# The end of a fused attention and convolution kernel: other places for the residual fetches, a product in place of DMA round trips, a last convolution that starts without halo copies

**Profiler page.** How to read it: one execution, slowest core, us unless ns; L and a number is a source line. 1 busy time by engine, 2 the same in 40 slices (tenths; PEclk the granted TensorE clock), 3 DMA queues, 4 the chain that set the end, 5 groups by cost and what they waited for, 6 DMA issues and landing times.

```text
span 3228.1 us, 86901 instructions
## 1 busy us (share of the span) xinstructions
PE 2784.7 (86%) x39132; PEld 1176.4 (36%) x39132; DVE 2328.3 (72%) x2057; ACT 2011.5 (62%) x2317; POOL 23.2 (1%) x67
## 2 busy tenths in 40 slices
PE   3654799989999899989998999989998989899934
PEld 2552333333333333333333333333333333333312
DVE  7978994989788995899598977899688940410324
ACT  1103976767767676766766775767777666667414
POOL 0000000000000000000000000000000000000000
PEclk8876899999999999999999999999999999999977
DMA  2103666577756766576647775676757556866566
GB/s 61 10 1 51 86 77 86 76 92 101 89 85 87 106 77 94 72 109 82 87 72 94 104 89 80 88 105 81 102 76 107 72 71 81 102 91 82 72 125 121
DMA packets 81495, 269.69 MB, mean 84 GB/s; under 512 B 64592, under 2 KB 65360, under 8 KB 69200
## 3 DMA queue, kind: packets, MB, share of 16 engines
q1 hardware_dynamic: 81104, 263.86, 60.0%
HBM read 23.01 MB, written 12.85 MB: 11 GB/s over the span
## 4 chain that ended last, share of the span: by engine, by line
PE 67%; DVE 14%; ACT 8%; issue 7%; SPq 1%; DMA 1%; POOL 0%; DVEq 0%; POOLq 0%; ACTq 0%
PE conv_banks L817 42%; PE conv_banks L831 19%; ACT pair L676 4%; ACT half L676 3%; DVE half L1009 2%; PE side_banks L778 2%; DVE pair L1009 1%; DVE score_max L1098 1%; PE stat_bank L788 1%; ACT scores L662 1%; PE conv_banks L906 1%; PE side_banks L744 1%; DVE pair L1095 1%; PE conv_banks L852 1%; DVE scores L1024 1%
## 5 line engine op out<-in xcount | busy, mean ns | idle before, releaser
L817 PE MATMUL conv_banks<-pair,w_cells 128*32 128x392 f32 x17664 | 1542.3, 498 | 43.6 <-issue 30.3
L676 ACT ACTIVATE pair<-conv_banks,b_cells 32x784 f32<-32x784 f32 x1316 | 1212.9, 922 | 566.9 <-PE conv_banks L831 500.2
L831 PE MATMUL conv_banks<-half,w_cells 64*32 64x392 f32 x18432 | 876.6, 507 | 141.7 <-ACT pair L676 61.4
L817 PEld LDWEIGHTS conv_banks<-pair,w_cells 128*32 128x32 f32 x17664 | 551.0, 109 | 978.8 <-issue 926.4
L676 ACT ACTIVATE half<-conv_banks,b_cells 32x392 f32<-32x392 f32 (+1 forms) x780 | 520.3, 667 | 198.3 <-PE conv_banks L831 126.6
L831 PEld LDWEIGHTS conv_banks<-half,w_cells 64*32 64x32 f32 x18432 | 336.8, 107 | 661.9 <-issue 614.4
L1009 DVE TENSOR_SCALAR half<-conv_banks,b_cells 32x392 f32<-32x392 f32 (+1 forms) x180 | 114.4, 636 | 326.5 <-PE conv_banks L831 168.3
L1009 DVE TENSOR_SCALAR pair<-conv_banks,b_cells 32x784 f32<-32x784 f32 x220 | 227.5, 1034 | 108.2 <-PE conv_banks L831 98.1
L1022 DVE TENSOR_TENSOR scores<-qkv 128x1792 f32<-128x1792 f32 x98 | 198.0, 2020 | 93.4 <-ACT qkv L657 93.2
L662 ACT ACTIVATE scores<-scores 128x1792 f32<-128x1792 f32 x104 | 176.7, 1699 | 100.7 <-DVE scores L1100 57.4
L1032 DVE TENSOR_REDUCE score_max<-scores 128x112 f32<-128x1792 f32 x98 | 198.0, 2020 | 9.5
(11 more groups left out here) (95 smaller groups left out, 1095.2 us busy)
## 6 DMA issues: line engine op xcount, KB each, us to landing
pair<-pair SPq DMA_DIRECT2D x384, 391.9 KB, 8.6
half<-half SPq DMA_DIRECT2D x352, 192.4 KB, 5.4
x_block<-in_x SPq DMA_DIRECT2D x64, 98.0 KB, 5.5
stream<-in_xs SPq DMA_DIRECT2D x8, 784.0 KB, 9.1
x_scratch<-stream SPq DMA_DIRECT2D x8, 784.0 KB, 7.5
pair<-x_scratch SPq DMA_DIRECT2D x8, 784.0 KB, 16.0
out_dram<-pair SPq DMA_DIRECT2D x32, 196.0 KB, 4.3
half<-half SPq DMA_DIRECT2D x176, 7.1 KB, 4.6
```

Of the source, the lines that this page charges most:

```text
L676: done = nc.scalar.activation(dst, src, ACT.Relu, bias=b_ap)
L817: done = nc.tensor.matmul(conv_ps[32 * q:32 * q + 32, n + b, 0:QN], w, P[row][:, QG * s + BG * (q // 2):QG * s + BG * (q // 2 + 1), BX * ( ...
L831: done = nc.tensor.matmul(conv_ps[32 * q:32 * q + 32, n + h, 0:QN], w_all[rows, at:at + 32], T[rows, QG * u + BG * (q // 2):QG * u + BG * ...
```

**Timings so far.**

- time, median of 3 runs: 3230.14 us (3226.65 to 3231.54)
- the profiled execution's own time: 3229.92 us
- its span: 3228.1 us
- PE busy: 2784.7 us (86% of the span)
- DVE busy: 2328.3 us (72%)
- ACT busy: 2011.5 us (62%)
- PE's granted clock, mean: 0.952 of full speed
- output written by line 583: 32 DMAs of 196.0 KB, median 4.3 us to landing
- fetches of line 517: 8 DMAs of 784.0 KB, median 16.0 us to landing

**Computes.**

```python
x = x + attention(gn(x))      # windows of 4 x 4, 16 heads
x = x + conv3x3(gn(x))        # 16 -> 16 channels
x = x + grid(gn(x))           # 4 columns x 4 rows of cells, each a 3x3 convolution with relu
x = x + L3(gn(x))

def L3(x, weight_int8, scale_weight, bias):
    scale_input = max(|x|) / 128              # one maximum over all 8 images
    x_q = round(clip(x / scale_input, -127, 127))
    return conv3x3(x_q, weight_int8) * (scale_input * scale_weight) + bias
```

**Modification.**

1. **Fetches.** SP_LAST now puts the fetch of image 0 ahead of unit 8's place in SP's walk, image 1 ahead of unit 10's, and images 2 to 6 ahead of unit 16's, which is behind the halo copy sent after unit 15. Each waits only for the cells that read the tile it overwrites. The last image goes no longer through DRAM: four DMAs of 196 KB copy it from X2 to XF[1]'s partitions 96 to 127.
2. **Extremes.** DVE multiplies an identity by amx, PE multiplies a matrix of ones by it, and DVE reduces the product from PSUM; the norm parameters are laid out by four DVE copies. The DMAs through DRAM go.
3. **First tiles without halo copies.** Tiles 0 to 6 use nine products on Q alone with six further weight blocks; w3 is 768 KB instead of 384 KB, and its conversion twice as wide. These tiles wait for Q's chunks only. The copies for the first half of t = 0 go. The four chunks of t = 1 are scaled and rounded after tiles 1, 3, 5 and 7 instead of before tile 0. POOL clears QH's borders earlier.
4. **Output.** It is stored as it lies in SBUF, (2, 128, 56 * 112), by six DMAs of all 128 partitions (4, 5, 5, 5, 5 and 4 tiles); the host puts it in order.

```diff
-SP_LAST = {NL - 4: [("last", 0)]}
+SP_LAST = {8: [("last", 0)], 10: [("last", 1)], NL - 2: [("last", 2)]}
...
-                    sp.wait_ge(conv_done, NS - 4)
-                    sp.sem_inc(sp_held, 1)
-                    sp.wait_ge(x3_stored, (B - 1) * 16)
-                    load_last(0, 0, 4)
-                    load_last(1, 4, B - 1)
+                    rows = 1 if d < 2 else 2
+                    sp.wait_ge(conv_done, unit_base(m) + 1 + max(
+                        k for k, (cell, _, _) in enumerate(units_in(m)) if cell[1] < rows))
+                    if d == 0:
+                        sp.sem_inc(sp_held, 1)
+                        sp.wait_ge(x3_stored, (B - 1) * 16)
+                    if d < 2:
+                        load_last(0, d, d + 1)
+                    else:
+                        load_last(0, 2, 4)
+                        load_last(1, 4, B - 1)
...
             sp.dma_start(w3f, w3).then_inc(w3_in, 16)
+            sp.wait_ge(added, B)
+            for q in range(NQ):
+                sp.dma_start(XF[1][96:128, q * QG * W:(q + 1) * QG * W],
+                             X2[32 * q:32 * q + 32].rearrange("p g w -> p (g w)")).then_inc(xf_in[1], 16)
...
+            def store_out(n):
+                first, end = OUT_PARTS[n]
+                t = first // 14
+                sp.wait_ge(summed, end)
+                at = slice(4 * (first - 14 * t) * W, 4 * (end - 14 * t) * W)
+                sp.dma_start(out[t][:, at], XF[t][:, at]).then_inc(out_stored, 16)
+            send_q(0, 1)
+            store_out(0)
+            send_q(1, 0)
+            store_out(1)
+            send_q(1, 1)
+            for n in range(2, len(OUT_PARTS)):
+                store_out(n)
...
 @block.gpsimd
-            pool.wait_ge(added, B)
+            pool.wait_ge(conv_done, NS - 2)
...
 @block.scalar
             for s in range(28):
                 act.wait_ge(conv3_done, s + 1)
                 ps = conv_ps[:, s % 4, 0:4 * W]
                 nc.scalar.activation(ps, ps, ACT.Identity, bias=swF[:, 1:2], scale=scF[:, 6:7]).then_inc(scaled, 1)
+                if s in SECOND_Q:
+                    if s == SECOND_Q[0]:
+                        act.wait_ge(xf_in[1], (3 + NQ) * 16)
+                    scale_in(1, SECOND_Q.index(s))
...
 @block.tensor
+            pe.wait_ge(amax_ready, 1)
+            nc.tensor.matmul(amax_ps, ones[:], amax_each, start=True, stop=True).then_inc(amax_shared, 1)
...
             for s in range(28):
                 t, g = s // 14, 4 * (s % 14)
-                if g % HG == 0:
+                alone = s < Q_ALONE
+                if alone:
+                    pe.wait_ge(q_ready, (g + 4) // 14 + 1)
+                elif g % HG == 0:
                     pe.wait_ge(q_halo[t][g // HG], 8 * 16)
                 if s >= 4:
                     pe.wait_ge(summed, s - 4 + 1)
-                for q in range(6):
+                for q in range(9 if alone else 6):
...
 @block.vector
-            nc.vector.tensor_reduce(amx[:], ext[:, 0, :], AX.X, ALU.max).then_inc(amax_ready, 1)
+            last.inc(nc.vector.tensor_reduce(amx[:], ext[:, 0, :], AX.X, ALU.max))
+            last.wait()
+            nc.vector.tensor_scalar(amax_each, eye, amx[:, 0:1], None, ALU.mult).then_inc(amax_ready, 1)
+            for m in range(4):
+                at = slice(32 * m, 32 * m + 32)
+                last.inc(nc.vector.tensor_copy(prmF[at], nm3[at, 2:4, m:B:4]))
             dve.wait_ge(w3_in, 16)
             dve.wait_ge(conv_done, NS)
             nc.vector.tensor_copy(w3b, w3f).then_inc(w3_ready, 1)
-            dve.wait_ge(prm_in, 9 * 16)
-            last.inc(nc.vector.tensor_reduce(scF[:, 0:1], amaxF, AX.X, ALU.max))
+            dve.wait_ge(amax_shared, 1)
+            last.inc(nc.vector.tensor_reduce(scF[:, 0:1], amax_ps, AX.X, ALU.max))
...
             for s in range(28):
                 t, g = s // 14, 4 * (s % 14)
                 xc = XF[t][:, g * W:(g + 4) * W]
                 dve.wait_ge(scaled, s + 1)
                 nc.vector.tensor_tensor(xc, conv_ps[:, s % 4, 0:4 * W], xc, ALU.add).then_inc(summed, 1)
+                if s in SECOND_Q:
+                    quantise(1, SECOND_Q.index(s))
...
+Q_ALONE = 7
+SECOND_Q = [1, 3, 5, 7]
+OUT_PARTS = [(0, 4), (4, 9), (9, 14), (14, 19), (19, 24), (24, 28)]
```

More of the change, by code:

```diff
@@ L310, in conv_block @@
         dev1 = sb("deviation1", [BP, 1])
+        eye_sb = sb("identity", [BP, BP])
+        eye = eye_sb[:]
+        ones = sb("ones", [128, 128])
         ext = sb("extremes", [128, 2, B])
@@ L552, in _ @@
             sp.dma_start(w3f, w3).then_inc(w3_in, 16)
[L553 to L586, removed]
@@ L590, in _ @@
+            sp.wait_ge(out_stored, len(OUT_PARTS) * 16)
         @block.gpsimd
         def _(pool):
+            pool.memset(ones[:], 1.0).then_inc(ones_set, 1)
             pool.memset(minus_half[:], -0.5).then_inc(half_set, 1)
@@ L634, in _ @@
             rstd_of(B - 1, 2)
-            pool.wait_ge(added, B)
+            pool.wait_ge(conv_done, NS - 2)
             n = 0
             for t in range(2):
-                for T in (Q[t], QH[t]):
-                    n = clear(T[:, :, 0:XP:XP - 1], q_zeroed, n)
+                n = clear(QH[t][:, :, 0:XP:XP - 1], q_zeroed, n)
                 for g in (0, G - 1):
                     n = clear(QH[t][:, g, 1:XP - 1], q_zeroed, n)
+            pool.wait_ge(added, B)
+            for t in range(2):
+                n = clear(Q[t][:, :, 0:XP:XP - 1], q_zeroed, n)
             pool.wait_ge(q_zeroed, n)
@@ L699, in _, with scale_in @@
             body(B - 1)
-            act.wait_ge(scales_ready, 1)
[L702 to L709, removed]
+            def scale_in(t, c):
+                if t:
+                    act.wait_ge(q_ready, c + 1)
+                nc.scalar.activation(VF[:, c * 14 * W:(c + 1) * 14 * W], XF[t][:, c * 14 * W:(c + 1) * 14 * W],
+                                     ACT.Identity, bias=scF[:, 4 + t:5 + t], scale=scF[:, 2 + t:3 + t]
+                                     ).then_inc(v_ready, 1)
+            act.wait_ge(scales_ready, 1)
+            act.wait_ge(xf_in[0], 4 * 16)
+            for c in range(NQ):
+                scale_in(0, c)
             for s in range(28):
@@ L903, in _ @@
                     pe.wait_ge(summed, s - 4 + 1)
-                for q in range(6):
-                    T, dx = (Q, QH)[q // 3][t], q % 3
-                    done = nc.tensor.matmul(conv_ps[:, s % 4, 0:4 * W], w3b[:, q * 128:(q + 1) * 128],
-                                            T[:, g:g + 4, dx:dx + W], start=q == 0, stop=q == 5)
+                for q in range(9 if alone else 6):
+                    kind, dx = q // 3, q % 3
+                    up = 0 if kind == 0 or not alone else (-1, 1)[kind - 1]
+                    cut = 1 if g + up < 0 else 0
+                    T = QH[t] if kind and not alone else Q[t]
+                    w = (q if q < 3 or not alone else q + 3) * 128
+                    done = nc.tensor.matmul(conv_ps[:, s % 4, cut * W:4 * W], w3b[:, w:w + 128],
+                                            T[:, g + up + cut:g + up + 4, dx:dx + W],
+                                            start=q == 0, stop=q == (8 if alone else 5))
                 done.then_inc(conv3_done, 1)
@@ L1384, in _arrays @@
                             w8[:, :, ri - ro + 1, kx].T)
+    for q in range(6):
+        s, ri, kx = ((1, -1), (0, 2))[q // 3] + (q % 3,)
+        for m in range(4):
+            for ro in range(2):
+                if 0 <= ri - ro + 1 < 3:
+                    w3[m * 32 + 16 * s:m * 32 + 16 * s + 16, 6 + q, m * 32 + 16 * ro:m * 32 + 16 * ro + 16] = (
+                        w8[:, :, ri - ro + 1, kx].T)
     group = np.arange(CH) // 2
```

50 lines of the change are left out of this document (29 added, 21 removed).

**Forecast.** PE was busy nine tenths until the last 180 us, where the chain's idle stretches were the target; gains 13.7 + 12.85 + 5.0 + 14.1 = 45.65 us off the kernel before gave 3184.4 us on the median, range 3178 to 3195.

**Effect.** Faster: a run takes 1.4% less time than it did.

The changed kernel takes 3184.66 us in the median of 4 runs (3182.85 to 3186.43), the kernel before 3228.87 in the runs beside it; the ratio is 0.9863, with a 95% interval of 0.9846 to 0.9880. The forecast was 3184.4. The profiled execution of the changed kernel took 3186.43 us with a span of 3184.6, so against the span before of 3228.1 the gain to be accounted for is 43.5 us.

What follows compares the result with a forecast made beforehand.

Steps and rivals of the forecast that it cites:

- Wait before (3,3), 16.4 us: PE would start the last cell at 3101.7 instead of 3118.08, its halo copy going ahead of five late fetches: 16.4 us gained.
- I take that 2.7 us as delay of (3,2): Image 1's early fetch delays the halo copy for (3,2): 2.7 us lost, ends 0 and 4.05, leaving net 13.7.
- The last cell starts at the low clock in both: Cell (3,3) begins at the low clock before and after the change, so its 9.99 us stay.
- Extremes, 12.85 us: Between extremes and reduce, 14.76 us of DMA round trip removed, 1.9 us of work added: 12.85 us gained.
- The weights, cost 0: Weights land behind the five late fetches, 0.3 us before DVE needs them: cost 0, bounds 0 and 2 us.
- Start of the last convolution, 5.0 us: First product 3.8 us after the scales; PE ends 45.0 us after them instead of 50.0: 5.0 us gained.
- The stalls: In the last convolution PE waits 1.0 us before tile 12 and 1.3 us before tile 14.
- Stores, 14.1 us: Six large stores keep up, the last lands in 3.6 us; 5.1 us after the last product instead of 19.2: 14.1 gained.
- Stores at a fetch's rate: Rival at the end: stores run no faster than a fetch, 198 GB/s, and bound the end: 3194.8 us; 12%.
- The clock after short waits: Rival in the last convolution: PE's clock falls back after its two short stalls, up to 2.8 us each: 3190.0; 8%.
- The fetches behind the last copy: Rival before (3,3): late fetches mix with the last halo copy, the gap stays near 27.8 us: 3200.8; 5%.
- The slow case: Rival at the final stores: all-partition stores spread over too few DMA engines; at 70 GB/s the time is 3242; 2%.

Runs made afterwards that it cites:

- extra_store_wide: early_2_4 plus an unused 784 KB store from a tile of 128 partitions, where the changed kernel fetches image 1; 3184.24 us.
- amax_dram: Changed kernel with part 2 alone undone: extremes and norm parameters go through DRAM again; 3201.55 us.
- one_early: Changed kernel with image 1's fetch moved to the late group, six fetches ahead of the weights' DMA; 3181.71 us.
- combined: Changed kernel with images 0 to 3 fetched ahead of units 2, 4, 6, 8, tile 14 on Q alone, last store one tile; 3181.34 us.
- extra_load_wide: early_2_4 plus an unused 784 KB load into a tile of 128 partitions, where the changed kernel fetches image 1; 3186.55 us.
- early_2_4: Changed kernel with the fetches of images 0 and 1 moved ahead of units 2 and 4; 3183.15 us.
- fetches_old: Changed kernel with part 1's fetches alone undone: seven in one go ahead of unit 14's place; 3199.32 us.

**Why the prediction was right, point by point.**

- **Wait before (3,3), 16.4 us.** Measured 16.2. The neighbour, a pair of halo copies with fetches right behind it, was the right one: the last copy was issued at 3097.11 and PE went on 8.85 us later, for 8.66.
- **"I take that 2.7 us as delay of (3,2)".** This step was mis-sized: 4.7, beyond its upper end of 4.05 (3.7 to 4.8 over six profiles, 3.7 to 3.9 where the fetch stood 2.6 us ahead of the copy). The row was of another kind, a store over 128 partitions, and such a transfer costs 0 at that place (extra_store_wide). The upper end, one fetch's time, was the nearer value. I had the fetch's own slowness, 198 GB/s, in the same part and did not use it.
- **"The last cell starts at the low clock in both".** It did, but took 0.6 us more: the granted clock was 0.50 for its first 4.6 us in the changed kernel, and for its first 3.4 us before. The thirteen profiles have the cell between 9.6 and 11.1 us, so this is scatter that the sum had at nothing.
- **Extremes, 12.85 us.** Measured 12.9; the conversion took 0.96 for 1.12. amax_dram confirms that the round trip is what went.
- **The weights, cost 0.** They came 1.3 us before they were asked for, forecast 0.3. The bound of 2 us was real: with one more fetch in front DVE waited 1.7 (one_early).
- **Start of the last convolution, 5.0 us.** Measured 6.1. The stalls were 0.5 and 1.6 us, forecast 1.0 and 1.3. The rest is PE's clock: the window from 3140 shows a mean of 0.93, and the first 54 products took 11.8 us, where 18 at the old pace of 6.20 us and 36 at 0.191 would be 13.1. That is luck: the other profiles have 11.7 to 13.2 for the same 54 products.
- **Stores, 14.1 us.** Measured 13.0; the last store landed in 4.5 us instead of 3.6. That they keep up was right.
- **The rivals.** Stores at a fetch's rate: something near it happened with DMAs of 16 partitions (213 GB/s, 14.0 us longer), not with 128. The clock after short waits: it did not fall after waits of 0.5 and 1.6 us; the 84 products behind the second took 16.17 us, 0.19 each, the pace of the full clock. The fetches behind the last copy did not mix with it. The slow case, a store over too few engines, had no sign of life at 274 GB/s.

The sum was 45.65 for a measured 43.5 in the span, so the profile's own time came out 2.1 us above the forecast, 3186.43 for 3184.3. That the median stands 0.3 from it owes something to chance: its runs reach from 3182.85 to 3186.43.

**What to carry to other kernels.**

Cost a transfer ahead of a halo copy by a neighbour that reaches the same number of partitions, not only the same bytes, and put transfers that nothing waits for where the queue has slack: two dictionary keys were worth 4.7 us of waiting here. Where a kernel ends in a serial chain, look there for small round trips through DRAM and for an output layout with short pieces over few partitions; here each was worth more than ten microseconds. Parts that shorten the chain pay only as long as the drain behind it keeps up, so undo each alone before crediting it.

**What the runs showed of the hardware that was not expected.**

- 784 KB ahead of a pair of halo copies delayed them by 3.7 to 4.8 us into 32 partitions, by 0.33 us as a load into 128 and not at all as a store from 128 (one execution each for the last two).
- After the same wait of 3.4 us the next 48 products took 5.85 us in some profiles (before, combined, extra_store_wide; also extra_load_wide after 3.73), with a granted clock that fell to 0.50 about a microsecond after PE had gone on, and 4.19 in others (early_2_4, one_early, fetches_old), with 1.00 throughout.
- Back-to-back stores of 16 partitions ran at 213 and 216 GB/s with the engines 0.99 and 0.90 busy, stores of 128 partitions at 274 GB/s and 0.66.
- Executions differ by up to 9.5 us before the end of the seventh image, whatever the edit, and by 0.3 us from there to the wait before (3,2). The end stretch of the changed kernel's two profiles agrees to 0.1.
